# Other slot tables for a software-pipelined attention block: the same operations, issued in another order, with other owners of the three shared PSUM banks

**Trace summary.** The page is one execution under the profiler, slowest core; times in us unless marked ns, Lnnn a source line. Parts: engine busy times, 40 slices in busy tenths (PEclk is TensorE's granted clock), DMA queues, the critical chain, the costliest instruction groups (busy, mean ns, idle before and its releaser), DMA issues.

```text
span 3460.4 us, 88132 instructions
## 1 busy us (share of the span) xinstructions
PE 3082.3 (89%) x33680; PEld 1856.7 (54%) x33680; DVE 2646.2 (76%) x6774; ACT 2167.8 (63%) x3802; POOL 2280.4 (66%) x2440
## 2 busy tenths in 40 slices
PE   1269999999898998989999998999989899998997
PEld 0136655555555555556555565555556555555554
DVE  4758787778877787877877788777877778777776
ACT  1337666666666666656666666766666666665665
POOL 6576666765758666686666766676576856668562
PEclk7589999999999999999999999999999999999999
DMA  3000010100101000000101001010000100010000
GB/s 117 31 1 2 2 35 11 47 11 14 32 15 43 2 26 20 29 29 2 32 14 42 15 8 35 8 53 2 23 23 20 38 2 26 20 38 14 2 2 26
DMA packets 43486, 78.69 MB, mean 23 GB/s; under 512 B 10048, under 2 KB 10048, under 8 KB 42560
## 3 DMA queue, kind: packets, MB, share of 16 engines
q1 hardware_dynamic: 36992, 71.42, 6.4%
q10 hardware_dynamic: 6080, 1.64, 0.2%
HBM read 56.27 MB, written 16.78 MB: 21 GB/s over the span
## 4 chain that ended last, share of the span: by engine, by line
PE 62%; POOL 11%; DVE 10%; issue 8%; ACT 4%; POOLq 0%; DVEq 0%; ACTq 0%
PE PS L1111 8%; PE PS L1088 8%; PE PS L1092 7%; PE PS L1091 7%; PE PS L1127 4%; PE PS L1147 3%; PE PS L1169 3%; PE PS L1149 3%; PE PS L1171 3%; PE PS L1170 3%; PE PS L1190 3%; PE PS L1151 3%; PE PS L1133 2%; PE PS L1115 2%; DVE AR L958 2%
## 5 line engine op out<-in xcount | busy, mean ns | idle before, releaser
L499 ACT ACTIVATE AR<-PS,SC 128x1024 f32<-128x1024 f32 (+3 forms) x768 | 692.1, 901 | 531.0 <-PE PS L1133 402.3
L920 DVE CUSTOM_DVE_ANT_0 PS<-PS,STR 128x512 f32<-128x512 f32 (+3 forms) x1536 | 824.6, 577 | 135.5 <-PE PS L1127 133.9
L1088 PE MATMUL PS<-WH,XT 128*128 128x388 f16 x2048 | 686.6, 335 | 48.8 <-DVE MX L906 33.5
L1091 PE MATMUL PS<-WL,XT 128*128 128x388 f16 x2048 | 685.8, 335 | 0.0
L1092 PE MATMUL PS<-WH,XT 128*128 128x388 f16 x2048 | 685.7, 335 | 0.0
L503 ACT ACTIVATE AR<-AR 128x1024 f16<-128x1024 f32 (+3 forms) x768 | 647.8, 843 | 24.4
L677 POOL TENSOR_TENSOR AR<-AR 128x1024 f16<-128x1024 f32 x192 | 409.7, 2134 | 367.1 <-ACT AR L503 355.2
L692 POOL TENSOR_TENSOR RN<-SS,HALF 128x8 f32<-128x8 f32 x256 | 442.2, 1728 | 292.0 <-DVE SS L1006 280.4
L958 DVE TENSOR_TENSOR AR<-AR 128x1024 f16<-128x1024 f32 (+3 forms) x576 | 555.7, 969 | 75.6 <-ACT AR L503 74.4
L1147 PE MATMUL PS<-AR 128*128 128x66 f16 x4608 | 500.5, 193 | 48.8 <-DVE AR L958 28.0
L1111 PE MATMUL PS<-AR 64*128 64x512 f16 (+3 forms) x4608 | 509.3, 327 | 30.3 <-ACT AR L499 29.2
(11 more groups left out here) (212 smaller groups left out, 6015.0 us busy)
## 6 DMA issues: line engine op xcount, KB each, us to landing
XW<-in_L_attn_x SPq DMA_DIRECT2D x112, 256.0 KB, 2.6
out<-ACC SPq DMA_DIRECT2D x64, 256.0 KB, 2.0
ACC<-in_L_attn_x SPq DMA_DIRECT2D x56, 256.0 KB, 2.7
AR<-in_L_attn_Wkv SPq DMA_DIRECT2D x1, 4096.0 KB, 24.2
ACC<-in_L_attn_x SPq DMA_DIRECT2D x2, 1024.0 KB, 10.1
AR<-in_L_attn_Wq SPq DMA_DIRECT2D x1, 2048.0 KB, 11.6
AR<-in_L_attn_Wout SPq DMA_DIRECT2D x1, 2048.0 KB, 8.4
WL<-in_L_attn_null_kv ACTq DMA_DIRECT2D x2, 512.0 KB, 26.5
```

The source lines that it names most:

```text
L499: e.activation(PR[:, n % 2, :, 0:wide], SB[:, :, 0:wide], ACT.Exp, scale=SIG).then_inc(s_p, 1)
L920: e.tensor_tensor_reduce(out=r[:, 0:n], in0=r[:, 0:n], in1=ST[:, u % 2, h, o:o + n], scale=1.0, scalar=LOW, op0=ALU.add, op1=ALU.max, accu ...
L1088: e.matmul(PJ, XT[:, k, xs], WH[:, k, p, :], start=k == 0, stop=False)
L1091: e.matmul(PJ, XT[:, k, xs], WL[:, k, p, :], start=False, stop=False)
```

**Starting point.**

- time, median of 3 runs: 3466.85 us (3460.25 to 3470.86)
- the profiled execution: 3462.17 us, span 3460.4 us
- PE busy: 3082.3 us, 89% of the span, 33680 matmuls
- DVE (VectorE) busy: 2646.2 us, 76%
- POOL (GpSimd) busy: 2280.4 us, 66%
- ACT (ScalarE) busy: 2167.8 us, 63%
- chain that ended last: PE 62%, POOL 11%, DVE 10%, issue 8%, ACT 4%
- DMA: 78.69 MB, mean 23 GB/s

**Reference program.**

```python
x = L0_attn_x
xn = _layernorm(x, axis=-1)
x = x + _L0_attn_ref(xn, ...) + _L0_ffn_ref(xn, ...)

# in _L0_attn_ref: a second layer norm ahead of Wq, none ahead of Wkv
q = (xn @ Wq) ...;  k, v = split(x @ Wkv);  two null keys and values ahead of k and v
q = _l2norm(q) * q_scale;  k = _l2norm(k) * k_scale
sim = einsum('bhid,bhjd->bhij', q, k) * 8 + slopes * bias      # bias = -|distance|
attn = softmax(where(causal, -neg, sim))
out = einsum('bhij,bhjd->bhid', attn, v) ... @ Wout
```

**Modification.** Only tables and hold times change: no instruction is added, dropped or resized. Steps of many kinds move by one to eight slots, and since the banks are dealt by the tables and by `HOLD`, the shared banks get other tenants in another sequence.

```diff
--- before.py
+++ after.py
@@ -44,53 +44,53 @@
 STEPS = [(qc, kt) for qc in range(2) for kt in range(4 * qc + 4)]
 NS = len(STEPS)
 PL_POOL = (0, 4, 8)
-W_PIECE = [40, 43, 48, 52, 56, 60, 64, 71, 72, 73, 78, 84]
-W_MAX = [42, 46, 50, 54, 58, 62, 66, 73, 74, 75, 79, 86]
+W_PIECE = [40, 42, 44, 52, 56, 60, 64, 71, 72, 73, 78, 84]
+W_MAX = [44, 46, 46, 54, 58, 63, 66, 73, 74, 75, 80, 85]
 W_SCORE = [84, 88, 92, 94, 100, 104, 108, 111, 116, 120, 122, 126]
-W_PLOW = [88, 92, 96, 98, 104, 108, 112, 114, 119, 124, 126, 128]
-W_VALUE = [89, 95, 99, 101, 107, 109, 114, 118, 124, 128, 130, 132]
-W_ON = [102, 136]
-W_OTP = [106, 140]
-W_OTS = [108, 142]
-W_OTL = [110, 145]
-W_OP = [116, 122, 129, 131, 149, 153, 156, 161]
-W_ADD = [116, 124, 130, 131, 150, 155, 158, 162]
+W_PLOW = [88, 93, 98, 98, 104, 108, 112, 114, 119, 124, 126, 130]
+W_VALUE = [89, 96, 100, 101, 107, 109, 114, 118, 124, 129, 130, 132]
+W_ON = [103, 137]
+W_OTP = [105, 140]
+W_OTS = [107, 142]
+W_OTL = [110, 146]
+W_OP = [116, 120, 128, 130, 149, 150, 153, 161]
+W_ADD = [116, 122, 129, 130, 150, 152, 155, 165]
 W_PROJ = [z for z in [0, 5, 12, 21, 24, 30, 36, 40] for k in range(KC)]
-W_KV = [4, 8, 14, 23, 26, 32, 38, 44]
-W_VL = [4, 10, 16, 24, 28, 32, 41, 46]
-W_STRIP = [21, 27]
-W_SQ = [16, 22, 35, 47]
-W_SS = [16, 26, 41, 46]
-W_POW = [17, 29, 44, 53]
-W_TP = [26, 38, 49, 66]
-W_HI = [27, 40, 52, 68]
-W_LO = [32, 45, 56, 68]
-W_ROWS = [38, 80]
+W_KV = [4, 8, 14, 23, 26, 31, 37, 44]
+W_VL = [3, 10, 17, 24, 28, 32, 41, 46]
+W_STRIP = [25, 29]
+W_SQ = [15, 22, 36, 46]
+W_SS = [16, 26, 42, 46]
+W_POW = [17, 29, 45, 52]
+W_TP = [27, 38, 49, 66]
+W_HI = [29, 38, 52, 68]
+W_LO = [32, 44, 56, 68]
+W_ROWS = [35, 75]
 W_SHIFT = [56, 87]
 W_CTP = [62, 93]
-W_CT = [62, 94]
-W_NX = [56, 88]
-W_NL = [60, 96]
-W_NTP = [66, 98]
+W_CT = [63, 94]
+W_NX = [56, 91]
+W_NL = [59, 96]
+W_NTP = [69, 99]
 W_NT = [68, 100]
 
 W_XA = [-98, -94, -90, -86, -82, -78, -74, -70]
 W_STAT = [-94, -90, -86, -82, -78, -74, -70, -66]
-W_XB = [-67, -58, -57, -46, -45, -38, -29, -27]
-W_XF = [-41, -39, -30, -27, -23, -15, -9, -2]
-W_XH = [-41, -35, -30, -23, -16, -11, -6, 1]
-W_XL = [-35, -32, -30, -20, -18, -7, -1, 3]
-W_XTP = [-30, -26, -19, -15, -9, 0, 6, 12]
-W_XT = [-32, -25, -19, -14, -8, 1, 7, 13]
-W_SMALL = [-63, -60, -55, -50, -42]
-W_VSC = [-23]
-W_BASE = [88, 90, 98, 107, 118, 137, 147, 147]
-W_BN = [95, 104, 112, 120, 122, 136, 149, 155]
-W_BM = [100, 108, 115, 123, 127, 145, 152, 158]
-W_BA = [100, 110, 117, 124, 131, 146, 153, 159]
-
-
-HOLD = [2.6, 3.2, 3.1, -1.8, 3.3, 7.4, 4.0, 5.0]
+W_XB = [-67, -59, -58, -53, -47, -40, -31, -31]
+W_XF = [-41, -40, -30, -27, -22, -13, -8, -2]
+W_XH = [-43, -35, -30, -25, -15, -12, -8, 1]
+W_XL = [-36, -32, -31, -23, -19, -7, 6, 9]
+W_XTP = [-31, -26, -19, -15, -10, 0, 6, 12]
+W_XT = [-32, -25, -19, -12, -11, 2, 8, 13]
+W_SMALL = [-62, -61, -55, -54, -45]
+W_VSC = [-30]
+W_BASE = [88, 89, 96, 113, 114, 135, 143, 144]
+W_BN = [97, 104, 115, 120, 123, 137, 151, 155]
+W_BM = [102, 110, 117, 123, 126, 144, 151, 157]
+W_BA = [102, 112, 117, 124, 133, 146, 152, 158]
+
+
+HOLD = [2.6, 2.7, 3.1, 3.2, 3.3, 5.9, 3.5, 7.0]
 SLOTS = range(-4, SL * NU + 200)
```

**Forecast.** The prediction took TensorE to bound the steady part, with only its waits to win: 21 us (banks) + 6 (strips) - 7 (low part of x) = 20 us won, giving 3447 us, range 3400 to 3490 us.

**Effect.** Faster: a run takes 2.2% less time than it did.

The kernel after takes 3390.52 us (median of 4 runs, 3389.0 to 3392.47) against 3467.07 us for the kernel before (4 runs, 3460.25 to 3470.86): the ratio is 0.9782, with a 95% interval of 0.9765 to 0.9799.

A forecast was written before the change was run, and what follows sets the result against it.

The forecast's parts named there:

- TensorE is the bound, and only its waits can be won: Steady part: TensorE idle about 26 us in 400, about 210 us in all, the most an order of steps can win.
- The shared banks: Wout products (42.6 us) and score steps (22.0 us) wait for VectorE's row maxima; a third of 64.6 us won: 21 us.
- The piece in the slot of the Wout product at 156: Second half of Wout products: moves to 150 and 153 avoid the next unit's piece at 156's slot; within the 21 us.
- the hold time of the shift rows: Shared banks: a bank of the shift rows now counts as held for 3.2 slots, not -1.8; no size of its own.
- The strips: GpSimd: strips move to 25 and 29, no longer ahead of the square and low part; 6 of 13.7 us won.
- The low part of x in the slot of its own transpose: Tile 6, slot -1 to 6: one wait of about 1 us in each of seven batches, costing 7 us.
- The strongest way to the other side: New bank sequence: one more 0.5 us wait in each of 64 units, no gain elsewhere, 3499 us; slower had chance 0.30.

**Why the prediction had the direction right and the size wrong.**

The prediction said 3447 us, 20 us less than before; 76.6 us were won, and 3390.5 us lie below its range of 3400 to 3490 us. The main cause of the measured outcome is twofold: ten one-slot moves in the chain of norms (evictions of the projection, low parts of V, squares, their sums, powers), which gave 32.9 us when they alone were new, and the new slots of the steps that share three PSUM banks, with a new dealing of these banks, which gave 34.4 us alone. The direction was forecast from the banks, with a chance of 0.50; the other of the two parts was not in the sum. The bank tables (34.4 us), all other steps of a unit, the chain of norms among them (37.3 us), and the layer norm with the base rows (3.5 us, not clear of the noise), each group new by itself, add up to 75.2 of the 76.6 us.

- **TensorE is the bound, and only its waits can be won.** The prediction put TensorE's idle time in the steady part at 26 us in 400. That held: it fell to 19 us, and 50.5 us of the span of the profiled executions are idle time that went. But the span fell by 71.9 us, and 21.4 us of this are busy time, with the same 33680 matmuls. The granted clock over the execution rose from 0.966 to 0.971, and busy time times clock is the same within 0.2% (3082.3 x 0.966 = 2978, 3060.9 x 0.971 = 2972). So the claim that waits are all that an order can win was wrong: another order can also run at another clock. How much of the 21.4 us is the order's is less sure, as executions of the kernel before had clocks from 0.962 to 0.969, and those of the kernel after from 0.968 to 0.972. A place where the clock falls, in the kernel before (stretch, its length, busy us and instructions of TensorE, its weight loads, VectorE, ScalarE and GpSimd, granted clock, DMA share, GB/s):

```profile
1480.00:1490.00 10.00, 8.82 (x114) 5.67 (x113) 6.63 (x18) 6.63 (x11) 9.65 (x9) 1.00 0.16 53
1490.00:1500.00 10.00, 5.45 (x66) 3.19 (x64) 4.91 (x13) 4.69 (x9) 9.65 (x10) 0.88 0.10 29
1500.00:1510.00 10.00, 10.00 (x85) 6.19 (x85) 7.61 (x24) 5.35 (x12) 8.81 (x10) 0.78 0.12 28
```

  In a stretch in which TensorE is busy 5.45 of 10 us the granted clock falls to 0.88, and in the next, with TensorE busy all the time, its mean is still 0.78, a mix of the 2.4 and the 1.2 GHz level; there it gets 85 matmuls done. GpSimd is busy 9.65 of 10 us meanwhile, with the base rows. The Trainium skill, TensorE: Matmul & The Clock Gate, section What's actually happening, says that a hardware block sets the clock by how busy the engine has recently been; the rows agree. This very dip is still there in the kernel after:

```profile
1460.00:1480.00 20.00, 15.92 (x175) 9.49 (x175) 14.41 (x36) 10.71 (x21) 19.05 (x19) 0.83 0.11 28
```

  Less idle time in all doesn't mean a higher clock, either. With the value products, their low parts and the normalisation of the output moved alone, idle time rose from 378.1 to 390.1 us, and yet the clock was 0.969 and busy time 3070.6 us. With the products with Wout moved alone, idle time fell to 358.6 us at a clock of 0.963, with 3091.1 us busy. What in the new order raised the clock stays open.

- **The shared banks: right mechanism, too small a term.** The prediction took a third of 64.6 us as won, 21 us, from the waits of the Wout products and of the score pieces for VectorE's row maxima. This is the term that was mis-sized. With the bank tables and hold times alone new, these two rows fell by 22.5 us, near the 21, but not as described: from 42.6 to 14.1 us for the Wout products, while that of the score pieces rose from 22.0 to 28.0 us. The prediction counted these two rows only: all waits that end with a bank set free fell by 41.6 us in that kernel, transposes among them, and the time by 34.4 us. In the kernel after they fell by 68.4 us, from 132.6 to 64.2, and the two rows to 10.3 + 11.5 = 21.8 us. Of what it named, the products with Wout alone gave 13.4 us and cut their wait from 42.6 to 11.7 us; putting the score pieces back to their old slots in the kernel after cost 18.7 us. (The piece in the slot of the Wout product at 156 is not that of the next unit, as the prediction has it, but that of the one after it: 156 - 2 x 48 = 60.) What the hold time of the shift rows did by itself, which the prediction named too, stays open: it was not timed alone.

- **The strips: right size alone, gone in the sum.** The prediction took 6 us for a strip that no longer stands ahead of GpSimd's low part. The strips alone gave 5.5 us (ratio 0.9982, 0.9967 to 0.9996), and the wait for that low part fell from 13.7 to 5.0 us. In the kernel after, that wait is 17.5 us: the new tables of base rows and layer norm, alone, raise it to 24.8 us.

- **The low part of x in the slot of its own transpose: no cost.** The prediction charged 7 us, a wait of about 1 us in each of seven batches. The trace of the kernel after shows no wait for it behind 200 us, and the tables of a batch (its layer norm and base rows) alone gave a ratio of 0.9991 (0.9981 to 1.0001). A slot is a place in each engine's order, not a time: that two engines meet in one slot says nothing about who is there first.

- **The chain of norms: missing from the sum.** This is the step that failed most. The prediction goes by TensorE's waits and who ended them, and has no term for the row of 28.0 us in which TensorE waits for VectorE's low part of the exponentials, nor one for what VectorE itself waited for. Ten entries of W_KV, W_VL, W_SQ, W_SS and W_POW, each moved by one slot, gave 32.9 us (ratio 0.9905, 0.9891 to 0.992) with TensorE's program unchanged. TensorE's idle time fell by (3460.4 - 3082.3) - (3431.6 - 3074.4) = 20.9 us in its profile, and its busy time by 7.9 us. Its wait for VectorE's low part fell from 28.0 to 8.2 us. The trace shows one place of the new order, at which TensorE itself did not wait: VectorE idled 1.96 us for an eviction by ScalarE, at a low part of V in slot 16, with the low part of the exponentials of one step behind it, whose operand had been written 3.4 us before VectorE took up the low part of V; with the entry at 17 this low part of the exponentials starts 3.6 us earlier in its unit. TensorE's waits at that step fell from 17.1 to 2.4 us. The Trainium skill, Perfetto Trace Analysis, section Tensor Engine Instruction, calls VectorE, ScalarE and GpSimd strictly first in, first out; the trace agrees with it for VectorE here. So much is shown of the order; how the 32.9 us come about is not. 11.1 of the 19.8 us by which that wait fell lie in the eighth units of the batches, which got only 0.5 us shorter each, with other waits in its place; the time was won in the third and the fourth units (1.8 and 1.5 us each). No entry was timed by itself.

- **The strongest way to the other side** was a new bank wait of 0.5 us in each of the 64 units. One new wait of that rate did come: score pieces idle 64 times, for 32.6 us in all against 9.8 us before, with no cause that the profile names. Another came with the value products, their low parts and the normalisation of the output moved alone: score pieces waited for the eviction of the shift rows 64 times, 34.4 us in all against 4.2 us. Both were outweighed, the second in a kernel that took 3459.28 us for 3463.24 us. The case with no gain elsewhere didn't hold.

**What to carry to other kernels.**

In a software pipeline the list of waits of the bounding engine is where to begin, and not where to stop: for each row of it, look at the engine that ended the wait, at what that engine itself waited for just before, and at what ready work stood behind that. Ten moves by one slot, on engines that don't bound the kernel, were worth as much here (32.9 us) as all moves of the steps that share PSUM banks (34.4 us). Then cut the span by the repeating unit: a unit without company took 47.15 us before and after, and 9.25 of the 10.14 us that a batch of eight units fell by lay in three of them. It also shows where a wait that went has only made room for another.

**What the runs showed of the hardware.**

The same matmuls take another busy time in another order, by the granted clock: 3082.3 us at 0.966 and 3060.9 us at 0.971. Over the kernel before, the kernel after and nine others between them, busy time times granted clock stayed between 2968 and 2982 us, while busy time went from 3060.0 to 3091.1 us. The clock did not follow the total of idle time: it was 0.969 in a profile with 390.1 us idle and 0.963 in one with 358.6 us.

A wait that is taken away in one row is not won in full: with the products with Wout moved alone, 30.9 us less in their row were 14.9 us less over all waits for a bank, and gave 13.4 us.
